# Transposes of the identity in TensorE's waits of the feed-forward part of a decoder layer

## What was changed

PE takes a 128x128 float32 transpose of the identity, written to a PSUM bank that nobody reads at that time, 3 times and 5 times in two late steps of the cross-attention, 14 times behind `to_all(NORM)`, 8 times ahead of `to_all(OUT)`, once the third product of `out_` is made, and 12 times behind it. DVE takes six maxima of up ahead of `times_sigmoid(0)`, not five.

```diff
+KEPT_BUSY = {13: 3, 14: 5}
...
     for b in range(B):
         at["tensor"].setdefault(("cross", max(CROSS_UNITS + 4 + b // 2, 4 * b + 18), "b"), []).append(("turn_h", b))
+        if b in KEPT_BUSY:
+            at["tensor"]["cross", 4 * b + 18, "b"].append(("keep_busy", KEPT_BUSY[b]))
...
+    IDLE_BANK = 5
...
+    def keep_busy(pe, n):
+        for _ in range(n):
+            nc.tensor.transpose(ps[:, IDLE_BANK, 0:128], t["ident"], t["ident"])
...
         pe.wait_ge(*t["weights_kept"])
         to_all(NORM)
+        keep_busy(pe, 14)
         for k in range(3 * UNITS):
...
         to_all(GS)
-        to_all(OUT)
         made = [b + n for b, n in CUTS]
         pe.wait_ge(up_int, UNITS)
+        pe.wait_ge(o_done, FC)
+        keep_busy(pe, 8)
+        to_all(OUT)
+        keep_busy(pe, 12)
         for b, n, bank in PIECES:
...
-        up_maximum(0, 5)
+        up_maximum(0, 6)
         times_sigmoid(0)
-        up_maximum(5, 8)
+        up_maximum(6, 8)
         gs_maximum(0)
```

More of the change, by code:

```diff
@@ L212, in walk @@
             stages, self_step, cross_step = projection[engine](eng), self_attention[engine](eng), cross_attention[engine](eng)
-            stages = dict(stages, turn_h=lambda b: feed["turn_h"](eng, b))
+            stages = dict(stages, turn_h=lambda b: feed["turn_h"](eng, b), keep_busy=lambda n: feed["keep_busy"](eng, n))
             def taken(*key):
@@ L1606, in vector @@
                                      in1=xs[:, b:b + n, :].rearrange("p b d -> p (b d)"), op0=ALU.mult, op1=ALU.add).then_inc(y_done, 1)
-    return dict(sync=sync, tensor=tensor, scalar=scalar, gpsimd=gpsimd, vector=vector, turn_h=turn_h)
+    return dict(sync=sync, tensor=tensor, scalar=scalar, gpsimd=gpsimd, vector=vector, turn_h=turn_h, keep_busy=keep_busy)
 def _layouts(x):
```

## What the kernel has to compute

```python
def act_qdq(x):                      # one scale for the whole tensor
    qmax = 2.0 ** 15 - 1.0
    scale = jnp.maximum(jnp.max(jnp.abs(x)) / qmax, 1e-12)
    return jnp.clip(jnp.round(x / scale), -qmax - 1.0, qmax) * scale
x = act_qdq(layernorm(x))            # NORM
up = act_qdq(x @ w_up.T)             # UP   (weights are dequantised 4-bit ones, 384 x 128)
gate = act_qdq(x @ w_gate.T)         # GATE
sig = fixed_qdq_u16(sigmoid(gate))
gate = act_qdq(gate * sig)           # GS
o = act_qdq(gate * up)               # OUT
return residual + o @ w_down.T
```

## Baseline

| | us |
|---|---|
| median of 3 executions | 406.24 |
| the profiled execution, its own time | 407.36 |
| its span in the trace | 405.5 |
| PE busy | 310.6 (77%) |
| DVE busy | 298.9 (74%) |
| ACT busy | 250.0 (62%) |
| POOL (GpSimd) busy | 172.0 (42%) |
| mean granted TensorE clock | 0.874 of full |

### Its profile

How to read it: one execution, slowest core, us unless ns; L and a number is a source line. 1 busy time by engine, 2 the same in 40 slices (tenths; PEclk the granted TensorE clock), 3 DMA queues, 4 the chain that set the end, 5 groups by cost and what they waited for, 6 DMA issues and landing times.

```text
span 405.5 us, 9287 instructions
## 1 busy us (share of the span) xinstructions
PE 310.6 (77%) x3371; PEld 207.5 (51%) x3371; DVE 298.9 (74%) x649; ACT 250.0 (62%) x466; POOL 172.0 (42%) x175
## 2 busy tenths in 40 slices
PE   0856787797777787978579987899999869964067
PEld 0422555575555665656455664576767534321067
DVE  5754877975658958568368877789788757999972
ACT  1236878877586888584337655676776655858050
POOL 9134868875696888876002023191111200400000
PEclk9978589778898898686899998999999969989559
DMA  7446674375228385534023534252321000000003
GB/s 228 139 106 183 166 184 116 106 175 140 78 67 217 92 206 148 134 78 131 1 65 94 143 100 123 60 148 71 118 65 55 2 0 0 0 0 1 0 2 103
DMA packets 48845, 38.97 MB, mean 96 GB/s; under 512 B 36992, under 2 KB 41984, under 8 KB 48800
## 3 DMA queue, kind: packets, MB, share of 16 engines
q1 hardware_dynamic: 48800, 38.38, 35.3%
HBM read 28.15 MB, written 10.22 MB: 95 GB/s over the span
## 4 chain that ended last, share of the span: by engine, by line
PE 45%; DVE 25%; issue 11%; ACT 10%; POOL 6%; DMA 2%; ACTq 0%; DVEq 0%; SPq 0%; POOLq 0%
PE banks L1142 7%; PE banks L518 5%; PE banks L1154 4%; PE banks L826 4%; PE banks L1449 4%; PE banks L810 3%; PE banks L1462 3%; DVE F_part L1503 3%; PE banks L1125 3%; PE banks L1128 3%; DVE h L431 3%; DVE C_rowmax L1287 2%; PE banks L843 2%; POOL S_score L947 2%; ACT S_recip L903 2%
## 5 line engine op out<-in xcount | busy, mean ns | idle before, releaser
L947 POOL TENSOR_TENSOR S_score<-S_score,S_recip 128x768 f32<-128x768 f32 x32 | 58.2, 1819 | 24.6 <-ACT S_recip L903 24.0
L957 POOL TENSOR_SCALAR_AFFINE_SELECT S_score<-S_score 64x512 f32<-64x512 f32 x64 | 43.2, 675 | 6.8 <-POOL S_score L947 0.2
L1287 DVE TENSOR_REDUCE C_rowmax<-banks 128x4 f32<-128x512 f32 x64 | 43.8, 685 | 3.1 <-PE banks L1128 1.5
L1142 PE MATMUL banks<-early,S_recip 128*128 128x128 f32 x256 | 42.8, 291 | 2.6 <-DVE S_recip L1296 2.6
L810 PE MATMUL banks<-S_krows,S_qrows 78*64 78x128 bf16 x768 | 33.8, 249 | 14.3 <-ACT S_score L896 11.5
L1201 ACT ACTIVATE S_recip<-banks,C_rowmax 128x128 f32<-128x128 f32 x64 | 23.6, 369 | 33.9 <-DVE S_recip L1296 33.9
L1209 ACT ACTIVATE C_probT<-banks 128x512 f32<-128x512 f32 x64 | 38.1, 595 | 9.4 <-PE banks L1142 8.5
L810 PEld LDWEIGHTS banks<-S_krows,S_qrows 78*64 78x64 bf16 x768 | 28.4, 129 | 23.2 <-issue 10.8
L1449 PE MATMUL banks<-F_hT,wT 128*128 128x512 f32 x72 | 35.4, 650 | 2.9 <-DVE F_hT L1550 2.2
L1142 PEld LDWEIGHTS banks<-early,S_recip 128*128 128x128 f32 x256 | 27.4, 143 | 16.2 <-issue 10.5
L1296 DVE TENSOR_TENSOR S_recip<-C_rowmax,banks 128x384 f32<-128x384 f32 x64 | 35.0, 548 | 0.9
(11 more groups left out here) (155 smaller groups left out, 679.8 us busy)
## 6 DMA issues: line engine op xcount, KB each, us to landing
S_krows<-rows_self SPq DMA_DIRECT2D x32, 288.0 KB
S_qrows<-rows_self SPq DMA_DIRECT2D x16, 288.0 KB
S_qrows<-rows_cross SPq DMA_DIRECT2D x16, 288.0 KB
S_krows<-rows_cross SPq DMA_DIRECT2D x16, 288.0 KB
rows_self<-P_self_part SPq DMA_DIRECT2D x32, 128.0 KB, 2.7
rows_cross<-P_cross_part SPq DMA_DIRECT2D x32, 128.0 KB, 3.6
x_sb<-in_x SPq DMA_DIRECT2D x4, 256.0 KB, 6.3
context<-in_ctxT SPq DMA_DIRECT2D x4, 256.0 KB, 4.6
```

Of the source, the lines that this page charges most:

```text
L947: pool.tensor_tensor(s, s, recip[:, n % 2, :, :, :], ALU.mult).then_inc(mul_done, 1)
L957: pool.affine_select(out=part, in_=part, compare_op=ALU.is_ge, fill=MASKED, base=0, pattern=[[0, 2 * PAIRS], [-1, HALF]], channel_multipli ...
L1142: last = nc.tensor.transpose(p_t[n % 2][:, j, :], shifted[n % SHIFTS][:, j, :], t["ident"][:, :])
L1287: dve.tensor_reduce(rowmax[n % 2][:, :], p_s[n % 2][:, :, :], AX.X, ALU.max).then_inc(max_done, 1)
```

## Timing with the edit

The kernel now needs 1.2% less time.

The changed kernel took 401.87 us (median of 13 executions, 399.15 to 406.19) against 406.46 us for the kernel before (median of 13, 404.35 to 409.94): 4.6 us less by the medians, a ratio of 0.9875 with a 95% interval of 0.9844 to 0.9906. The profiled execution of the changed kernel was the quickest of its 13, 399.15 us with a span of 397.4. It must not be set against the 405.5 of before as it stands: 4.7 of the 8.1 us between the two spans lie ahead of the first global maximum, which DVE reduces at 325.76 before and at 321.06 after. In the six experiments that place lies between 324.69 and 328.22, so it scatters.

What follows compares the result with a forecast made beforehand. PE was taken to bound the kernel at gate and output, both partly at half clock, with DVE bounding it between. 406.24 - 1.7 - 2.9 - 0.5 = 401.1 us, within 399.4 to 404.0.

Steps and rivals of the forecast that it cites:

- the gate: Gate start: the first 28 instructions, 14.20 us, would take 12.25 at full clock; up to 1.95 us less, 1.7 taken.
- the output: Output's 96 instructions: 13.28 us would become 10.2 at full clock; 2.9 of the 3.1 us counted as gained.
- moved maximum: DVE ahead of the first product with the sigmoid: one short reduction goes into idle time, 0.5 us less.
- The fear that 14 transposes at half clock would push the gate back: Ahead of the gate: 14 transposes at half clock take 3.1 us in a 2.21 us wait, starting it 0.9 us late.
- The eight in the attention's last steps: Before the gate: with the 14, these early transposes should keep the clock up or bring it back before the gate.
- 47 in 5 us: Output: the full-clock rate assumed for PE, by which its 96 instructions would take 10.2 us.
- twenty transposes: Ahead of the output: from about 383.4 they fill PE's wait, for 2.9 us gained.
- The last twelve: Right ahead of the output: 2.6 us at half clock in a wait of 2.68, hardly delaying the first batch.

## Looking back

### Why the prediction was right, and where one term was not

The forecast was 401.1 us, 5.1 less than before, from three terms: the gate 1.7 us, the output 2.9, a moved maximum 0.5. Measured were 401.87 us, 4.6 less by the medians, ratio 0.9875 (0.9844 to 0.9906). The main cause is the one forecast: TensorE does the start of the gate and part of the output at full clock instead of half. In the profiles the gate's first 28 instructions went from 14.20 to 12.28 us and the output's 96 from 13.28 to 11.90, and DVE's stretch with the moved maximum got 0.6 us shorter. With only the transposes around the gate left in, the kernel took 403.82 us, and with only those around the last small matmul 404.62, both against 406.62; with only the sixth maximum of up moved ahead of the first product it took 406.52. The three medians' gains, 2.8, 2.0 and 0.1 us, add up to 4.9. That the clock at the output follows what TensorE does ahead of it fits all eight profiles: without transposes there the clock came back 3.7, 4.9 and 5.4 us into the output; with 12 to 22 of them, 0.6 to 2.0 us into it or 2.6 us ahead of it; with 28 ahead of the last small matmul, 5.6 us ahead of it.

- **The gate: mechanism right, size a little low.** It was said that 28 instructions of 14.20 us would take 12.25 at full clock, of which 1.7 us would be gained. They took 12.28 in the changed kernel, 1.9 us less, at a granted clock of 1.00 from the last turns on. The small matmul ahead of the gate ran at full clock too, so that the gate started 0.3 us sooner behind the first maximum. The fear that 14 transposes at half clock would push the gate back did not come true: they took 1.69 us at full clock, and PE then waited 0.68 us for the first operand.
- **The eight in the attention's last steps cost nothing.** The last transpose of the attention's own (of `on`) comes right behind the first three of them; from it to the column maximum of NORM it is 3.86 us in the changed kernel and 3.87 before. Whether they or the 14 hold the clock was not tried.
- **The moved maximum: right.** 0.5 us was said. The stretch from the product's start to the column maximum of up went from 8.71 to 8.11 us, since the sixth reduction fills a wait for ScalarE. With this alone the ratio was 0.9988 (0.9966 to 1.0010), too little for the times to show.
- **The output: the term that was mis-sized.** 3.1 us were said to be on offer and 2.9 to be gained; the changed kernel's profile shows 1.38, from 13.28 to 11.90. Two steps failed in it. First, the price at full clock: "47 in 5 us" counts instructions that overlap the edges of the stretch, and made 10.2 us. With the clock up ahead of all of it (28 transposes from the second product on) the output took 10.98, so half clock had cost 2.30 us, not 3.1. The right rate was to be had before: DVE took the last two pieces of two batches, 12 instructions each, 1.34 us apart, 0.112 us an instruction. Second, it was taken for granted that twenty transposes would bring the clock back ahead of the output. They come as eight, a pause of 0.55 us, the small matmul and twelve, and in the changed kernel the clock was at half until 384.50 and back by 384.75, 2 us into the output. Left without the eight, the output took 11.29 us, against 11.90 with them; with two more transposes in the pause, the clock was back 2.6 us ahead of the output, which took 10.98. The last twelve took 2.77 us at half clock, not the 2.6 that was said, and delayed nothing: from the column maximum of OUT to the first output instruction it was 3.60 us, against 3.69. So the twenty did bring the clock back sooner, but not soon enough; that the pause is the reason is suggested by these profiles, one of each kernel, and not shown. The two pieces, in DVE's timeline of the kernel before:

```profile
401.46 0.48 DVE L1605 SCALAR_TENSOR_TENSOR h<-banks,F_step,x_sb 128x256 f32<-128x256 f32 x1 [0.59 <-PE banks L1462]
402.80 0.48 DVE L1605 SCALAR_TENSOR_TENSOR h<-banks,F_step,x_sb 128x256 f32<-128x256 f32 x1 [0.86 <-PE banks L1462]
```

- **What was not foreseen: the third round (the second round of up).** In the changed kernel's profile the clock fell to half at 350.5, in a wait of PE, and stayed there to 357.25, so that the round's 18 instructions took 10.55 us, not 9.59. The small matmul of the fourth maximum queued behind them, and DVE had its result (`top` of GS) 11.62 us behind the column maximum of UP, not 10.82. This gave back 0.80 us. The kernel before has the clock at half in this round too, for 3.5 us of its 9.59, at no cost. With only the maximum moved the round ran at full clock in 8.05 us and the distance was still 10.82 us, as in all the experiments, three of which have the changed kernel's code up to there. So the 0.80 us look like scatter of one execution and not like an effect of the change.

By the profile, against the forecast: the output gave 1.5 us less, the third round took 0.8 us back, the start and the course of the gate gave 0.5 us more, the maximum 0.1 us more. The profile's stretch from the first maximum to the end is 3.4 us shorter, or 4.2 without the third round's 0.80; with the gate's transposes, the output's and the moved maximum each alone it got 2.7, 1.7 and 0.4 us shorter, together 4.8. The medians differ by 4.6. That they came within 0.5 us of the 5.1 forecast is in part luck, as the output's term was 1.5 us too large by the profile and the gate's 0.5 us too small.

How the clock decides fits what the Trainium skill says in "TensorE: Matmul & The Clock Gate", Part 1: the gate has two levels and judges how busy the array has been in periods that run free of the kernel's work, so that the moment of the change differs from run to run. This case's traces agree, as far as one profile of each kernel can: three kernels whose code at the output is the same and has no transposes there (before, only the transposes around the gate, only the moved maximum) took 13.28, 12.72 and 13.55 us for it, with the clock back 4.9, 3.7 and 5.4 us behind its start.

What stays open: the output's time was seen in one profile of each kernel, so how much of the 0.9 us between 11.90 and 10.98 the changed kernel loses on average is not settled, and the intervals of the times are too wide to confirm the worth of the closed pause. The part ahead of the first maximum, whose code the change hardly touches, scatters by 7 us over the eight profiles (321.06 to 328.22), more than the whole gain; only the medians average over it.

### What to carry to other kernels

A wait of TensorE ahead of a stretch that it bounds can cost that stretch too: here 1.9 us of 14.20 at the gate and 2.3 of 13.28 at the output were the price of half clock. Filler that reads ready data and writes an unused bank gave it back where it fitted into the wait: 14 transposes (1.69 us), with eight shortly before, gave 2.2 us at the gate. Where TensorE does not bound the stretch, half clock costs nothing as long as it stays so: in the second round of up 3.5 us at half were free, 6.75 us cost 0.8. Start the filler early: 28 transposes from 10 us ahead of the output went with 10.98 us for it, twenty from 5.9 us ahead with 11.90. It may also pay to leave no pause up to the real work: ten transposes that met the small matmul went with an output of 10.98 us, eight that left 0.55 us with one of 11.90, in one profile each. To price full clock, take the distance between two events with a known number of instructions between them, not the count of a fixed stretch, which includes those that cross its edges.

### What the runs showed of the hardware

The granted clock rose from 0.50 to 1.00 during 28 transposes with nothing else on the array (0.50 until 380.75, 1.00 from 381.00, transposes from 376.46 to 381.90). The Trainium skill says in "TensorE: Matmul & The Clock Gate", Part 4, that full clock does not engage for transpose mode, as it does not count as busy in the same way; for these float32 transposes of 128x128 the measurement says otherwise, and it decides.

Eight transposes with a pause of 0.55 us behind them did nothing for the return of the clock that one profile each could show: the output took 11.90 us with them and 11.29 without, and the kernels' ratios to the one before, 0.9875 and 0.9890, agree within their intervals. The same 96 output instructions took 10.98, 11.29, 11.69, 11.90, 12.72, 13.28 and 13.55 us in eight profiles (10.98 in two), the shorter the earlier the clock came back; the two of 10.98 are those in which it was back ahead of the output.
